# Attention kernel on one core: all transposed probabilities kept, attention products of a graph side by side

## The diff under test

`prob_t` gets a chunk axis and keeps the transposed probabilities of all twelve heads of a graph, so its three O tiles can stand next to each other. Memory for it comes from elsewhere: `h_lin` shares memory with `z`, `c_norm` with `x_in`, the second half of `qk_parts` goes, `row_sum` and `inv_sum` are one, the weight buffers lie in `prob_t` (five in place of three). The masks' parts are laid out on the host (`adj_b`) and loaded straight into `mask`, where GpSimd cuts the triangles in place; `adj_n` and two copies go. The vectors are loaded in two parts. All orders of all engines and the banks are new; the loop's order for TensorE is shown, the rest is left out.

```diff
 TENSOR_ORDER = (
-    (3, "P", 3), (3, "S", 7), (1, "G", 0, 0), (2, "X", 1, 0), (2, "X", 1, 1), (1, "G", 0, 1), (3, "P", 4),
-    (1, "G", 0, 2), (3, "O", 0), (1, "H", 0, 0), (3, "S", 8), (1, "H", 0, 1), (3, "P", 5), (1, "U", 0, 0),
-    (2, "CT", 0), (3, "S", 9), (2, "CT", 1), (3, "P", 6), (1, "U", 0, 1), (3, "S", 10), (2, "QK", 0), (3, "P", 7),
-    (3, "S", 11), (2, "QK", 1), (1, "X", 0, 0), (3, "P", 8), (1, "X", 0, 1), (3, "O", 1), (2, "V", 0), (3, "P", 9),
-    (3, "P", 10), (1, "T", 1, 0), (3, "P", 11), (1, "T", 1, 1), (2, "V", 1), (3, "O", 2), (1, "G", 1, 0),
-    (2, "S", 0), (3, "Y", 0), (2, "S", 1), (3, "Y", 1), (1, "G", 1, 1), (2, "S", 2), (1, "G", 1, 2), (2, "QK", 2),
-    (2, "S", 3), (1, "H", 1, 0), (2, "P", 0), (1, "H", 1, 1), (2, "S", 4), (2, "S", 5), (1, "U", 1, 0),
-    (1, "U", 1, 1), (0, "T", 0, 0), (0, "T", 0, 1), (2, "S", 6), (2, "P", 1), (2, "P", 2),
+    (3, "S", 10), (1, "U", 0, 1), (3, "S", 11), (3, "P", 7), (2, "QK", 0), (3, "P", 8), (2, "QK", 1),
+    (1, "X", 0, 0), (3, "P", 9), (1, "X", 0, 1), (2, "V", 0), (3, "P", 10), (3, "P", 11), (3, "O", 0), (3, "O", 1),
+    (3, "O", 2), (2, "S", 0), (1, "T", 1, 0), (2, "S", 1), (1, "T", 1, 1), (2, "S", 2), (3, "Y", 0), (1, "G", 1, 0),
+    (2, "S", 3), (1, "G", 1, 1), (3, "Y", 1), (1, "G", 1, 2), (2, "S", 4), (1, "H", 1, 0), (2, "P", 0),
+    (1, "H", 1, 1), (2, "P", 1), (1, "U", 1, 0), (2, "S", 5), (1, "U", 1, 1), (2, "S", 6), (2, "P", 2),
+    (0, "T", 0, 0), (2, "V", 1), (2, "S", 7), (0, "T", 0, 1), (2, "QK", 2), (1, "X", 1, 0), (2, "P", 3),
+    (1, "X", 1, 1), (0, "G", 0, 0), (2, "P", 4), (0, "G", 0, 1), (2, "P", 5), (0, "G", 0, 2), (2, "S", 8),
+    (0, "H", 0, 0), (2, "P", 6), (2, "S", 9), (0, "H", 0, 1), (1, "CT", 0), (1, "CT", 1), (0, "U", 0, 0),
 )
...
-        h_lin = sb("h_lin", [P, NB, H])
+        z = sb("z", [P, NB, H])
+        h_lin = z
...
-        qk_parts = sb("qk_parts", [P, 2, 2 * 2, NODES], F32R)
+        qk_parts = sb("qk_parts", [P, 2 * 2, NODES], F32R)
...
-        prob_t = sb("prob_t", [P, NB, HPC, NODES])
+        prob_t = sb("prob_t", [P, KC, NB, HPC, NODES])
...
             def load_adj_n(g):
-                if mask_ready.due(g, 0):
-                    sp.wait_ge(mask_ready.sem, mask_ready.at(g, 0))
+                last_u = tile_index("U", NB)
+                if gnn_free[1].due(g - 1, last_u):
+                    sp.wait_ge(gnn_free[1].sem, gnn_free[1].at(g - 1, last_u))
                     sp.sem_inc(passed, 1)
-                sp.dma_start(adj_n[:, :, :], adj[g].rearrange("(s p) j -> p s j", p=P)).then_inc(adjn_loaded.sem, 16)
+                sp.dma_start(mask[:, :, :].rearrange("p s j -> p (s j)"), adj_b[g]).then_inc(adjn_loaded.sem, 16)
...
-                    pool.affine_select(out=mask[:, b, 0:P], in_=adj_tr[:, b, 0:P], compare_op=ALU.is_ge, fill=0.0,
+                    pool.affine_select(out=mask[:, b, 0:P], in_=mask[:, b, 0:P], compare_op=ALU.is_ge, fill=0.0,
                                        base=0, pattern=[[-1, P]], channel_multiplier=1)
-
-                    src = adj_n[:, 0, P:2 * P] if b == 0 else adj_tr[:, 1, P:2 * P]
-                    pool.tensor_scalar(mask[:, b, P:2 * P], src, 1.0, 0.0, ALU.mult, ALU.add)
...
-                    h, half, copies = ((g - 1, 0, 2), (g - 1, 1, 1), (g, 0, 1))[c]
+                    h, half, copies = ((g - 1, 0, 2), (g, 0, 1), (g, 1, 1))[c]
                     if spread[half].due(h, SPREAD_DMAS * copies):
                         act.wait_ge(spread[half].sem, spread[half].at(h, SPREAD_DMAS * copies))
...
-                    h, done = (g, OUT["O", c - 1] + 1) if c else (g - 1, OUT["O", KC - 1] + 1)
-                    if k % PPC == 0 and out_full.due(h, done):
-                        act.wait_ge(out_full.sem, out_full.at(h, done))
+                    if k % PPC == 0 and out_full.due(g - 1, OUT["O", c] + 1):
+                        act.wait_ge(out_full.sem, out_full.at(g - 1, OUT["O", c] + 1))
                     act.wait_ge(pT_full.sem, pT_full.at(g, k + 1))
-                    act.activation(prob_t[:, :, 2 * pr:2 * pr + 2, qb * P:(qb + 1) * P],
+                    act.activation(prob_t[:, c, :, 2 * pr:2 * pr + 2, qb * P:(qb + 1) * P],
...
                             ins = pe.matmul(tile[i * D:(i + 1) * D, 0:NODES], v[:, b, head * D:(head + 1) * D],
-                                            prob_t[:, b, i, :], start=b == 0, stop=b == NB - 1)
+                                            prob_t[:, c, b, i, :], start=b == 0, stop=b == NB - 1)
```

More of the change, by code:

```diff
@@ L48 @@
 TENSOR_ORDER = (
[8 rows of a table removed]
[8 rows of a table added]
 )
 SCALAR_ORDER = (
[10 rows of a table removed]
[10 rows of a table added]
 )
 VECTOR_ORDER = (
[12 rows of a table removed]
[12 rows of a table added]
 )
 GPSIMD_ORDER = (
[1 row of a table removed]
     (1, "HL", 0, 0), (1, "HL", 0, 1), (1, "E", 0, 0), (1, "E", 0, 1), (1, "EL", 0, 0), (1, "EL", 0, 1),
[1 row of a table removed]
[2 rows of a table added]
 )
 SYNC_ORDER = (
-    (0, "ldx"), (1, "ldat"), (2, "stack", 0), (2, "ldac"), (2, "stack", 1), (0, "ldan"), (3, "store"), (1, "ldres"),
-    (2, "stack", 2),
+    (0, "ldx"), (2, "ldac"), (2, "stack", 0), (2, "stack", 1), (3, "store"), (0, "ldat"), (1, "ldres"),
+    (2, "stack", 2), (0, "ldan"),
 )
 WARM_FIRST = {
-    0: (0, 12), 2: (0, 8), 9: (0, 15), 11: (1, 13), 13: (1, 4), 22: (1, 5),
+    0: (0, 12), 2: (0, 7), 9: (5, 13), 11: (5, 12), 13: (5, 4), 22: (5, 5),
 }
 WARM_LAST = {
-    119: (4, 9), 125: (6, 5), 129: (3, 5),
+    104: (0, 11), 106: (7, 13), 125: (3, 3), 138: (4, 4), 152: (0, 3),
 }
@@ L261 @@
     (0, "LNXp"), (0, "MASK"), (0, "HL", 0, 0), (0, "HL", 0, 1), (0, "E", 0, 0), (0, "E", 0, 1), (0, "EL", 0, 0),
[2 rows of a table removed]
[2 rows of a table added]
     (1, "HL", 0, 0), (1, "HL", 0, 1), (1, "E", 0, 0), (1, "E", 0, 1), (1, "EL", 0, 0), (1, "EL", 0, 1), (0, "ACC"),
[4 rows of a table removed]
[5 rows of a table added]
 )
 GPSIMD_LAST = (
[8 rows of a table removed]
-    (1, "ACC"),
[8 rows of a table added]
 )
 SYNC_FIRST = (
-    (0, "ldx"), (0, "W", 0), (0, "W", 1), (0, "W", 2), (0, "ldan"), (0, "ldat"), (0, "VEC"), (0, "W", 3),
-    (0, "W", 4), (0, "W", 5), (1, "ldan"), (0, "ldres"), (1, "ldx"), (0, "W", 6), (0, "W", 7), (0, "ldac"),
-    (0, "W", 8), (0, "W", 9), (1, "ldat"), (2, "ldx"), (0, "stack", 0), (1, "ldres"), (0, "stack", 1),
-    (0, "stack", 2), (2, "ldan"), (2, "ldat"), (3, "ldx"), (3, "ldan"), (1, "ldac"), (1, "stack", 0), (0, "store"),
-    (1, "stack", 1), (2, "ldres"), (1, "stack", 2),
+    (0, "ldx"), (0, "W", 0), (0, "W", 1), (0, "W", 2), (0, "ldan"), (0, "ldat"), (0, "VEC", 0), (0, "W", 3),
+    (0, "W", 4), (0, "ldres"), (0, "W", 5), (0, "VEC", 1), (1, "ldx"), (0, "W", 6), (0, "W", 7), (0, "ldac"),
+    (0, "W", 8), (0, "W", 9), (1, "ldat"), (1, "ldan"), (2, "ldx"), (0, "stack", 0), (0, "stack", 1), (2, "ldan"),
+    (1, "ldres"), (2, "ldat"), (0, "stack", 2), (3, "ldx"), (1, "ldac"), (1, "stack", 0), (1, "stack", 1),
+    (0, "store"), (3, "ldan"), (3, "ldat"), (2, "ldres"), (1, "stack", 2),
 )
 SYNC_LAST = (
-    (2, "ldat"), (1, "ldan"), (1, "ldx"), (3, "ldac"), (3, "stack", 0), (3, "stack", 1), (4, "store"), (2, "ldres"),
-    (1, "ldat"), (3, "stack", 2), (2, "stack", 0), (2, "ldac"), (3, "store"), (2, "stack", 1), (1, "ldres"),
-    (2, "stack", 2), (1, "ldac"), (1, "stack", 0), (1, "stack", 1), (1, "stack", 2), (2, "store"), (1, "store", 0),
-    (1, "store", 1),
+    (1, "ldx"), (3, "stack", 0), (3, "ldac"), (3, "stack", 1), (4, "store"), (2, "ldres"), (1, "ldan"), (1, "ldat"),
+    (3, "stack", 2), (2, "stack", 0), (2, "ldac"), (2, "stack", 1), (3, "store"), (1, "ldres"), (2, "stack", 2),
+    (1, "ldac"), (1, "stack", 0), (1, "stack", 1), (1, "stack", 2), (2, "store"), (1, "store", 0), (1, "store", 1),
 )
 BANK = {
[9 rows of a table removed]
[9 rows of a table added]
 }
@@ L331, in tenants, with build @@
     return first, loop[0], end
-def build(nc, x, adj, adj_t, w, vec, out):
+def build(nc, x, adj, adj_t, adj_b, w, vec, out):
     ctx = ExitStack()
@@ L365, in build @@
         x_in = sb("x_in", [P, NB, H])
-        adj_n = sb("adj_n", [P, NB, NODES])
         adj_tr = sb("adj_tr", [P, NB, NODES])
@@ L378, in build @@
         att_lo = sb("att_lo", [P, NB, NODES], F32R)
-        z = sb("z", [P, NB, H])
         x1 = sb("x1", [P, NB, H])
@@ L385, in build @@
         rstd = sb("rstd", [P, NB])
-        x_stats = sb("x_stats", [P, NB, 6])
         x_mv = sb("x_mv", [P, NB, 2])
@@ L391, in build @@
         adj_c = sb("adj_c", [P, NB, NODES])
-        c_stats = x_stats
+        x_stats = c_stats = sb("pre_stats", [P, NB, 6])
         c_mv = sb("c_mv", [P, NB, 2])
@@ L395, in build @@
         c_rstd = c_var
-        c_norm = sb("c_norm", [P, NB, H])
+        c_norm = x_in
         acc = sb("acc", [P, NB, H])
@@ L408, in build @@
         row_sum = sb("row_sum", [P, 2 * PAIRS])
-        inv_sum = sb("inv_sum", [P, 2 * PAIRS])
-        row_scale = inv_sum
+        inv_sum = row_scale = row_sum
```

(76 more changed lines are left out.)

## The computation

```python
# graph attention, twice per graph
u_left  = einsum('bih,bjh->bij', h, h @ W_left.T) / temper
u_right = einsum('bih,bjh->bij', h, h @ W_right.T) / temper
u = u_left * adj_tri + u_left * diag_mask + u_right * swapaxes(adj_tri, 1, 2)
e = exp(u) * adj
ctx = (e / (sum(e) + 1e-10)) @ (h @ W_lin.T + b_lin)
h = relu(layer_norm(ctx))
# 12-head attention, once per graph; bias = adj + adj
scores = einsum('bqhd,bkhd->bhqk', q, k) * scale + bias
p = softmax(where(any(scores != 0), scores, -inf))
out = einsum('bhqk,bkhd->bqhd', p, v).reshape(b, n, h)
return out @ Wo.T + bo
# around both: x = x + layer(relu(layernorm(x)))
```

## Baseline

| what | before |
|---|---|
| time, median of 3 | 1828.28 us (1825.51 to 1832.54) |
| profiled execution, its own time | 1830.25 us |
| span of its profile | 1828.5 us |
| TensorE matmul busy | 1806.6 us (99%) |
| VectorE busy | 1631.8 us (89%) |
| ScalarE busy | 1314.6 us (72%) |
| GpSimd busy | 572.0 us (31%) |
| share of TensorE in the chain that ended last | 94% |

### One profiled run, no edit

One profiled execution on the slowest core, in us unless ns is written; L12 is line 12 of the kernel. 1 busy time (PEld: TensorE's weight loads), 2 busy tenths in 40 slices (PEclk: granted clock), 3 DMA queues, 4 the chain that ended last, 5 costly groups with the idle time before them and its releaser, 6 DMA issues.

```text
span 1828.5 us, 47674 instructions
## 1 busy us (share of the span) xinstructions
PE 1806.6 (99%) x13992; PEld 1717.0 (94%) x13992; DVE 1631.8 (89%) x5291; ACT 1314.6 (72%) x3734; POOL 572.0 (31%) x852
## 2 busy tenths in 40 slices
PE   8999999999999999999999999999999999999997
PEld 8999999999999999999999999999999999999986
DVE  6899899999899999899998999998999988998986
ACT  4387777787777777767777777877777777777776
POOL 2333232333232332322332323332323323223322
PEclk9999999999999999999999999999999999999999
DMA  5222332222332232322223322223322223222222
GB/s 213 70 79 85 107 112 75 94 83 83 112 110 70 84 100 83 112 98 80 75 91 104 112 76 93 83 83 112 111 70 84 99 83 112 98 80 81 71 93 93
DMA packets 146029, 171.64 MB, mean 94 GB/s; under 512 B 9408, under 2 KB 132288, under 8 KB 145856
## 3 DMA queue, kind: packets, MB, share of 16 engines
q1 hardware_dynamic: 145984, 171.09, 27.9%
HBM read 57.80 MB, written 12.58 MB: 38 GB/s over the span
## 4 chain that ended last, share of the span: by engine, by line
PE 94%; DVE 3%; issue 1%; ACT 1%; DMA 1%; DVEq 0%; POOL 0%; ACTq 0%
PE ps_bank L1006 65%; PE ps_bank L1143 9%; PE ps_bank L1095 7%; PE ps_bank L1165 5%; PE ps_bank L1128 5%; PE ps_bank L1053 2%; PE ps_bank L1102 1%; DMA weight_room<-in_w 0%; DVE neg_t L949 0%; ACT prob L753 0%; DVE g_lo L884 0%; DVE any_t L957 0%; DVE z L839 0%; PE ps_bank L1038 0%; PE ps_bank L1174 0%
## 5 line engine op out<-in xcount | busy, mean ns | idle before, releaser
L762 ACT ACTIVATE prob<-prob,inv_sum 128x256 f32<-128x256 f32 x746 | 334.4, 502 | 149.7 <-DVE inv_sum L970 149.6
L753 ACT ACTIVATE prob<-neg_t,neg_max 128x256 f32<-128x256 f32 x768 | 382.8, 502 | 65.0 <-DVE neg_max L949 33.4
L949 DVE CUSTOM_DVE_ANT_0 neg_t<-ps_bank,adj_c 128x256 f32<-128x256 f32 x768 | 292.2, 418 | 51.8 <-PE ps_bank L1128 40.4
L773 ACT ACTIVATE prob_t<-ps_bank 128x512 f32<-128x512 f32 x384 | 224.7, 595 | 94.2 <-PE ps_bank L1143 86.0
L957 DVE TENSOR_REDUCE any_t<-neg_t 128x2 f32<-128x512 f32 x384 | 258.8, 675 | 0.3 <-issue 0.2
L1143 PE MATMUL ps_bank<-ident,prob 128*128 128x128 f32 x1536 | 217.5, 273 | 4.1 <-POOL prob L673 2.6
L658 POOL TENSOR_TENSOR h_lin_lo<-h_lin,h_lin_hi 128x384 fp32r<-128x384 f32 x128 | 121.1, 947 | 261.3 <-ACT h_lin_hi L726 261.3
L1143 PEld LDWEIGHTS ps_bank<-ident,prob 128*128 128x128 f32 x1536 | 179.8, 141 | 12.7 <-issue 5.8
L713 ACT ACTIVATE g_hi<-ps_bank 128x512 fp32r<-128x512 f32 x192 | 114.2, 595 | 89.7 <-PE ps_bank L1006 89.7
L1006 PE MATMUL ps_bank<-hT_hi,w_hi_left 128*128 128x256 f32 x576 | 167.5, 291 | 1.9 <-DVE hT_lo L811 1.5
L1006 PE MATMUL ps_bank<-hT_hi,w_lo_right 128*128 128x256 f32 x576 | 161.0, 280 | 0.0
(11 more groups left out here) (137 smaller groups left out, 5775.4 us busy)
## 6 DMA issues: line engine op xcount, KB each, us to landing
qk_stack<-qk_parts SPq DMA_DIRECT2D x384, 256.0 KB, 2.6
x_in<-in_x SPq DMA_DIRECT2D x32, 384.0 KB, 3.1
x<-in_x SPq DMA_DIRECT2D x32, 384.0 KB, 3.1
out<-acc SPq DMA_DIRECT2D x31, 384.0 KB, 2.5
adj_n<-in_adj SPq DMA_DIRECT2D x32, 256.0 KB, 2.8
adj_tr<-in_adj_t SPq DMA_DIRECT2D x32, 256.0 KB, 2.7
adj_c<-in_adj SPq DMA_DIRECT2D x32, 256.0 KB, 2.7
weight_room<-in_w SPq DMA_DIRECT2D x4, 576.0 KB, 4.2
```

Of the source, the lines that this page charges most:

```text
L753: ins = act.activation(prob[:, k % PROB_BUFS, i, :], neg_t[:, k % 2, i, :], ACT.Exp, bias=neg_max[:, col:col + 1], scale=-1.0, accum_out=r ...
L762: ins = act.activation(prob[:, k % PROB_BUFS, i, :], prob[:, k % PROB_BUFS, i, :], ACT.Copy, scale=row_scale[:, col:col + 1])
L773: act.activation(prob_t[:, :, 2 * pr:2 * pr + 2, qb * P:(qb + 1) * P], banks[BANK[step]][:, :].rearrange("p (a b m) -> p a b m", a=NB, b=2 ...
L949: ins = dve.tensor_tensor_reduce(neg_t[:, k % 2, i, :], banks[BANK[step]][:, i * NODES:(i + 1) * NODES], adj_c[:, qb, :], -2.0, BIG, ALU.a ...
```

## Measured

Run time went down by 1.0%.

| what | before | after |
|---|---|---|
| time, median of 4 | 1828.18 us (1825.51 to 1832.54) | 1810.08 us (1809.62 to 1811.31) |
| span of the profile | 1828.5 us | 1809.6 us |
| TensorE matmul busy | 1806.6 us | 1792.6 us |
| time per turn of the loop (27 turns) | 55.50 us | 54.97 us |
| span outside the loop | 330.0 us | 325.4 us |

The ratio is 0.9898, with a 95% interval of 0.9883 to 0.9912. The time of a turn is read from the starts of the same tile in two turns that follow each other (of the attention products in the trace after: 951.46 - 896.48 = 54.98; over 26 turns 54.97). The span outside is the span less 27 turns. So of 18.9 us of span the loop gave 27 x 0.53 = 14.3, the start and the end 4.6.

The account below looks back on a forecast made before the run. The prediction took TensorE's stream per graph to bound the kernel in the middle of the run. It summed 1828 - 18 (attention products together) + 3 (new waits) = 1813 us, with 1801 to 1832 us in 8 cases of 10.

Parts of the forecast that it names:

- TensorE alone sets the middle of the run: From 160 to 1700 us TensorE is busy for 1539.25 of 1540.00 us; no wait is left there to remove.
- An island costs 0.21 to 0.38 us beyond its own stream, and two per graph are saved: 13 to 24 us over 31 graphs, 18 taken: Attention products in TensorE's stream: three separate ones pay this three times a graph, back to back once; 18 us saved.
- A few new waits, 3 us: Single query/key buffers and memory shared by layers tie engines closer together; a few waits should appear, costing 3 us.
- the 15 of the forecast: The forecast's net gain: 18 us saved on attention products less 3 us of new waits, from 1828 to 1813 us.
- Start and end left as they are: Start and end of the run: the forecast left them as they are, with no term in its sum.
- The strongest way to a slower kernel: Output product 1.4 us behind the third attention product: if the split needs 2.44, 1.0 us a graph lost, 1844 us.

## Looking back

### Why the prediction was right

The prediction was 1813 us, of 1801 to 1832; the measured time is 1810.08 us, and the main cause is the one it named. TensorE works on the attention products with 128x32 weights and on all else with 128x128, and each change of shape breaks its stream. Standing back to back, the three products of a graph pay for one entry and one exit; apart they pay for three. The number that shows it: with the three products moved apart again in the loop of the changed kernel, and nothing else undone, the time went from 1810.08 to 1827.60 us (kernel before on the same chip: 1829.22), with TensorE busy for 1539.80 of 1540 us in the middle. The two islands more (stretches of 128x32 products between 128x128 work) cost 0.62 us a turn there, 0.31 each on average; with the first product alone moved away, a turn was 0.40 us longer.

- **TensorE alone sets the middle of the run.** Right. It was busy for 1539.25 of 1540 us there before and is for 1539.81 now, at the same granted clock. With the two GpSimd copies per graph put back, the kernel took 1811.52 us and a turn of the loop 54.98 us, against 54.97.
- **An island costs 0.21 to 0.38 us beyond its own stream, and two per graph are saved: 13 to 24 us over 31 graphs, 18 taken.** Right in mechanism and about in price; the count was too high. The two islands of a turn measured 0.62 us, 27 x 0.62 = 16.7 us in the loop. The lists outside the loop keep most products apart: the first graph and one of the last four have two side by side, and the last graph's third product, before one stretch, is now two. So 55 islands went and not 62, and the one outside the loop is worth an estimated 0.3 us. Both parts of the price are in the trace: the three products take 2.72 us together and 1.00 us each apart, which is 0.28 of the 0.62, and the other 0.34 lies at the entries and exits, where the weight load doesn't run ahead. The Trainium skill, "TensorEngine Tiling (Array Packing)", section Key Properties, says that changing the tiling mode drains TensorE. The trace names the weights' shape and not the mode, and fits this: the load of the 128x32 weights and the first 128x128 load behind them start together with their own matmuls, the latter after 0.41 us idle, while the load of the transposes ahead starts 0.17 us before its matmuls.
- **A few new waits, 3 us.** Wrong in kind: no wait shows. From 160 to 1700 us TensorE is idle for 0.19 us, less than the 0.75 before. But the rest of the new order costs something else of nearly that size: with its products apart it takes 55.59 us a turn against 55.50 for the old one, 27 x 0.09 = 2.4 us. It has 15 stretches of transposes a turn where the old list has 10, which may be the reason; no run tests it. So the loop gave 14.3 us (16.7 less 2.4), near the 15 of the forecast, because what was taken for waits was lost nearly in full to something else. That is luck.
- **Start and end left as they are.** This term was wrong: outside the loop the span fell from 330.0 to 325.4 us, a quarter of the whole gain. In the first 46 us TensorE is idle for 4.43 us instead of 5.93, and in the last 29.6 us for 7.22 instead of 8.73. Part of this is not rest saved but filled: the warming matmuls grew from 20.4 to 22.8 us. The clock has a part too: before, TensorE waited 2.79 us until 22.42 us for a low part from VectorE, and from 20 to 30 us its granted clock was 0.83, so for some of that stretch it ran at the lower level, 1.2 GHz; an estimate is up to (1 - 0.83) x 10 = 1.7 us lost. In the changed kernel the longest wait in that stretch is 0.71 us and the clock stays at 1.00. No run took these parts apart.
- **The strongest way to a slower kernel**, the output product too close behind the third attention product, did not happen. The distance fell from 2.44 to 1.48 us, as forecast (1.4), and VectorE's last split of the result ends at 955.16 us, ahead of the output product at 955.66.

What the prediction had no word for is what the new lists are needed for. With the three products put together in the loop of the old kernel and its small buffer kept (so that two of the three read the third one's probabilities, the work being the same), it took 1859.42 us: 0.7 us a turn went out of the stream and about 1.8 us of delays came in, 1.1 of them at two places where single attention products had given VectorE the time to finish the low parts and to read a bank. With three places of the lists and banks changed to cure that, it took 1867.52 us, with other waits. The gain comes from the neighbourhood; that it arrives at the end is due to the new lists and buffers around it, and which of these are needed was not tested.

### What to carry to other kernels

Where TensorE is full, count its changes of weight shape: here each stretch of 128x32 products costs 0.2 to 0.4 us beyond its matmuls, 0.31 on average, so products of the odd shape belong side by side, even at the price of a three times larger buffer. Count them in the lists that run, those before and behind the loop too. Before moving such a product, see what its time covers: the tile behind it may have been waiting for another engine all along, and then the wait comes into the open. To test such a cause, undo the one placement in the new kernel and see that no wait appears; doing the placement alone in the old kernel mixes the cause with a stream that is no longer fed. And look for waits in the distances from start to start, not only in the idle time: a wait of 0.15 us ahead of one product showed no idle time at all, since TensorE's records overlap, and made an island look dearer than it is.

### What the runs showed of the hardware that was not expected

An island is paid for beside either number type. Entering costs the same: behind a context tile (fp32r) in the kernel before the product started at 905.35 us in place of 905.26, 0.09 us late, and in the changed kernel the eight transposes (fp32, like the attention products) ahead of the products hold the stream for 0.97 us, where eight of them ahead of other transposes took 0.87 (908.03 to 908.90 in the kernel before), so 0.10 us is lost. Leaving differs: with all three products apart and no wait, the first two records of a context tile behind one took 0.46 us (956.23 to 956.69) in place of the 0.36 that they take behind a projection, and three transposes behind another product took 0.30 (963.86 to 964.16) in place of 0.24 (954.53 to 954.77 in the changed kernel). So 0.10 us goes on the way out to fp32r and 0.06 to fp32. It is the shape of the weights, or the 32 output partitions that go with it, that has to stay the same; the two change together here.
